# A written-out drain between the attention groups and the expert slots of a fused layer

## What was changed

The last steps of part 1 are no longer run by `step` but written out on each engine. Between their operations stand the first slot steps (eight on PE and on DVE, three on ACT, which has the rest of them right behind). The early table ends right after the choice of group 14, ahead of group 15's maxima; on POOL the transfers of group 14 stand ahead of the power of group 15; the late table begins on DVE after slot step 6 and its turning on PE stands after slot step 7. Two waits on PE get other counts to suit the new order.

```diff
--- before.py
+++ after.py
@@ -315,13 +315,14 @@
 
 
 
-        LAST_LAG = 5
-        STEPS = GROUPS + LAST_LAG
         FIRST = -2
 
-        def run_part1(step):
-            for s in range(FIRST, STEPS):
+        def run_part1(step, end):
+            for s in range(FIRST, end):
                 step(Turn(0, 2, s), s)
+
+        def group(g):
+            return Turn(0, 2, g)
 
         def in_groups(s, lag):
 
@@ -567,8 +568,6 @@
             slots = slot_steps(step2)
 
             def step(t, s):
-                if s == 19:
-                    taken_slots()
                 if in_groups(s, 5):
                     route(t + -5, 1)
                     route(t + -5, 2)
@@ -585,7 +584,20 @@
                 if in_groups(s, 4):
                     route(t + -4, 0)
 
-            run_part1(step)
+            run_part1(step, 18)
+            route(group(13), 1)
+            route(group(13), 2)
+            route(group(13), 3)
+            route(group(14), 0)
+            route(group(14), 1)
+            route(group(14), 2)
+            route(group(14), 3)
+            taken_slots()
+            norm_h2(group(15))
+            route(group(15), 0)
+            route(group(15), 1)
+            route(group(15), 2)
+            route(group(15), 3)
             slots(PEELED2)
             run_part2(step2)
 
@@ -754,7 +766,15 @@
                     add_m(t + -1, 0)
                     add_m(t + -1, 1)
 
-            run_part1(step)
+            run_part1(step, 17)
+            number(group(14))
+            copy_y(group(15))
+            exps(group(15), 0)
+            exps(group(15), 1)
+            slots(2)
+            scale_values(group(15))
+            slots(1)
+            number(group(15))
             slots(PEELED2)
             run_part2(step2)
 
@@ -1096,8 +1116,6 @@
                     mul(t + -1, 5)
                 if s == 2:
                     centre_values()
-                if s == 18:
-                    end_table(0)
                 if in_groups(s, 3):
                     add_read(t + -3)
                     gate_of_h2(t + -3)
@@ -1125,11 +1143,50 @@
                 if in_groups(s, 1):
                     add_tap6(t + -1)
 
-            run_part1(step)
+            run_part1(step, 18)
+            choose_scaled(group(14))
+            place_base(group(13))
+            choose_logits(group(14))
+            choose_top(group(14))
+            choose_is_top(group(14))
+            choose_ramp(group(14))
+            choose_first(group(14))
+            choose_one(group(14))
+            end_table(0)
+            maxima(group(15), 0)
+            place_ranks(group(14))
+            place_base(group(14))
+            maxima(group(15), 1)
+            place_own(group(14))
+            place_sum(group(14))
+            place_rows(group(14))
+            slots(1)
+            divide(group(15))
+            gate_of_m(group(15))
+            slots(2)
+            add_read(group(15))
+            gate_of_h2(group(15))
+            stats_h2(group(15))
+            moments_h2(group(15))
+            add_eps_h2(group(15))
+            slots(1)
+            choose_scaled(group(15))
+            choose_logits(group(15))
+            choose_top(group(15))
+            choose_is_top(group(15))
+            choose_ramp(group(15))
+            choose_first(group(15))
+            choose_one(group(15))
+            slots(1)
+            place_ranks(group(15))
+            place_base(group(15))
+            place_own(group(15))
+            place_sum(group(15))
+            place_rows(group(15))
+            slots(2)
             begin_table(1)
-            slots(4)
+            slots(1)
             end_table(1)
-            dve.wait_ge(table_ready, 2)
             slots(PEELED2)
             run_part2(step2)
 
@@ -1199,7 +1256,7 @@
                           start=True, stop=True).then_inc(y_mm, 1)
 
             def values(g):
-                bank_free([(base_ready, -2), (h2_ready, -1)], g)
+                bank_free([(base_ready, -1 if g.offset == GROUPS - 1 else -2), (h2_ready, -1)], g)
                 pe.wait_ge(mT_ready, g.count(1, 1))
                 if g.offset == 0:
                     pe.wait_ge(values_folded, 2)
@@ -1266,7 +1323,7 @@
             def ranks(g):
 
 
-                bank_free([(h2_ready, 1)], g)
+                bank_free([(h2_ready, 0 if g.offset == GROUPS - 2 else 1)], g)
                 pe.wait_ge(onehot_ready, g.count(1, 1))
                 chosen = onehot[0:HALF, g.of(2)]
                 pe.matmul(rank_out, before_bf[0:HALF, :], chosen, start=True, stop=False)
@@ -1363,8 +1420,6 @@
                     value_means()
                 if in_groups(s, -1):
                     conv(t + 1, 5)
-                if s == 16:
-                    turn_table(0)
                 if in_groups(s, 1):
                     read(t + -1)
                 if in_groups(s, -1):
@@ -1374,8 +1429,21 @@
                 if s == -1:
                     turn_weights()
 
-            run_part1(step)
-            slots(4)
+            run_part1(step, 16)
+            turn_m(group(15))
+            ranks(group(13))
+            turn_table(0)
+            keys(group(15))
+            scores(group(15), 0)
+            ranks(group(14))
+            scores(group(15), 1)
+            values(group(15))
+            slots(3)
+            read(group(15))
+            slots(1)
+            slots(1)
+            ranks(group(15))
+            slots(3)
             turn_table(1)
             slots(PEELED2)
             run_part2(step2)
```

## The computation

```python
h = tok(x)                      # sum over 7 taps of patch * tanh(x @ w[tap])
h = h + attn(layernorm(h))      # y + softmax over the query axis, causal, of y Wq (y Wk)^T, times y Wv
n = layernorm(h)
idx = argmax(n @ Wg + bg)       # one of 8 experts for each token
out = h + relu(n @ W1[idx] + b1[idx]) @ W2[idx] + b2[idx]
```

## Baseline

| | before |
|---|---|
| time, median of 3 runs | 348.03 us (347.92 to 348.3) |
| the profiled execution: time / span | 348.45 us / 346.5 us |
| granted TensorE clock, mean of the span | 0.946 |
| PE, DVE, ACT, POOL busy | 89%, 82%, 64%, 68% |
| POOL, transfers to `routed` (L534) | 64, 67.2 us busy |
| POOL, scatters to the output (L561) | 70, 68.1 us busy |

### Profiler output for the unedited kernel

The page is one execution under the profiler, slowest core; times in us unless marked ns, Lnnn a source line. Parts: engine busy times, 40 slices in busy tenths (PEclk is TensorE's granted clock), DMA queues, the critical chain, the costliest instruction groups (busy, mean ns, idle before and its releaser), DMA issues. The chain is left out here.

```text
span 346.5 us, 6979 instructions
## 1 busy us (share of the span) xinstructions
PE 309.8 (89%) x1711; PEld 226.7 (65%) x1711; DVE 284.9 (82%) x1113; ACT 222.9 (64%) x659; POOL 235.6 (68%) x266
## 2 busy tenths in 40 slices
PE   7989999999999999999999985842999999999940
PEld 5445666766666667657657644531899999999940
DVE  0889899999999999999999998246688888888830
ACT  3668888888888888888888775410344444444410
POOL 4442657787787797787788785517577777777770
PEclk9999999999999999999999998585699999999995
DMA  5881002012102101101000000023045333333210
GB/s 148 242 292 33 8 23 63 24 39 62 39 23 62 41 23 61 48 17 61 17 16 31 18 15 30 30 66 100 31 126 134 109 105 98 104 95 95 69 31 0
DMA packets 28855, 22.77 MB, mean 66 GB/s; under 512 B 4243, under 2 KB 26390, under 8 KB 28688
## 3 DMA queue, kind: packets, MB, share of 16 engines
q1 hardware_dynamic: 24528, 14.03, 14.9%
q0 software_dynamic: 4288, 8.30, 7.2%
HBM read 13.42 MB, written 9.48 MB: 66 GB/s over the span
## 5 line engine op out<-in xcount | busy, mean ns | idle before, releaser
L1175 PE MATMUL conv_bank<-xT,tokw 128*128 128x500 f32 x224 | 107.6, 588 | 0.9 <-ACT xT L607 0.7
L534 POOL DMA_INDIRECT routed<-rows,row_at x64 | 67.2, 1050 | 32.7 <-issue 18.0
L561 POOL DMA_INDIRECT out_dram<-done_rows,tl x70 | 68.1, 973 | 24.8 <-issue 15.3
L773 DVE TENSOR_TENSOR prod<-conv_bank,xT 128x500 f32<-128x500 f32 x112 | 73.7, 669 | 8.3 <-ACT conv_bank L613 8.1
L613 ACT ACTIVATE conv_bank<-conv_bank 128x500 f32<-128x500 f32 x112 | 62.3, 580 | 10.5 <-PE conv_bank L1175 10.4
L527 POOL TENSOR_TENSOR prod<-prod 128x500 f32<-128x500 f32 x48 | 59.1, 1244 | 8.3 <-DVE prod L773 7.1
L1175 PEld LDWEIGHTS conv_bank<-xT,tokw 128*128 128x128 f32 x224 | 37.9, 190 | 25.0 <-issue 22.1
L1040 DVE TENSOR_TENSOR res<-tl,b_s 128x128 f32<-128x128 f32 x70 | 20.6, 294 | 14.5 <-PE conv_bank L1298 6.6
L507 POOL TENSOR_TENSOR norm<-norm,power_s 125x4 f32<-125x4 f32 x16 | 17.2, 1073 | 18.5 <-DVE norm L810 18.4
L710 ACT ACTIVATE xsT<-conv_bank 128x128 f32<-128x128 f32 x27 | 7.5, 277 | 31.9 <-PE conv_bank L1312 31.9
L519 POOL TENSOR_TENSOR rows<-rows,power_s 125x4 f32<-125x4 f32 x16 | 16.8, 1048 | 15.2 <-DVE rows L899 13.9
(11 more groups left out here) (207 smaller groups left out, 748.3 us busy)
## 6 DMA issues: line engine op xcount, KB each, us to landing
tl<-routed SPq DMA_DIRECT2D x70, 65.5 KB, 1.9
x_in<-in_x_dram SPq DMA_DIRECT2D x16, 256.0 KB, 3.1
out_dram<-done_rows,tl POOLq DMA_INDIRECT x70, 2.3
w_s<-in_L_ffn_W_dram SPq DMA_DIRECT2D x1, 1024.0 KB, 6.1
w_s<-in_L_ffn_W_dram SPq DMA_DIRECT2D x2, 512.0 KB, 7.9
b_s<-in_L_ffn_b_dram SPq DMA_DIRECT2D x1, 1024.0 KB, 9.6
routed<-rows,row_at POOLq DMA_INDIRECT x64, 2.3
routed<-padding_rows SPq DMA_DIRECT2D x9, 65.5 KB
```

The source lines that it names most:

```text
L534: pool.indirect_dma_start(out=routed, out_offset=bass.IndirectOffsetOnAxis(ap=row_at[:, g.of(2), j:j + 1], axis=0), in_=rows[:, g.of(2), j ...
L561: pool.indirect_dma_start(out=out_rows, out_offset=bass.IndirectOffsetOnAxis(ap=tl[:, j.of(RING), TOKEN:ROW].bitcast(UINT32), axis=0), in_ ...
L773: dve.tensor_tensor(prod[:, g.of(2), k].rearrange("p (b t) -> p b t", b=PER), w, xT[:, g.of(2), :, k:k + L], ALU.mult).then_inc(conv_mul, 1)
L1175: pe.matmul(bank_of_tap(g, k), tokw[:, k, :], xT[:, g.of(2), :, TAPS - 1:TX], start=True, stop=True).then_inc(conv_mm, 1)
```

## Measured

New time over old: 0.9846, so faster.

| | before | after |
|---|---|---|
| time, median of 4 runs each | 348.16 us (347.92 to 348.5) | 341.65 us (341.26 to 344.64) |
| the profiled execution: time / span | 348.45 / 346.5 us | 341.98 / 340.1 us |
| granted TensorE clock, mean of the span | 0.946 | 0.954 |
| first scatter / last scatter starts at | 248.86 / 337.65 | 242.84 / 331.19 |

The change is faster, by 1.2 to 1.9%: the ratio of the times on record is 0.9846, 95% interval 0.9812 to 0.9879. The difference of these medians is 6.5 us, and their ratio by itself is 0.981. (The 344.64 us run is one of four, and there is no trace of it.)

A forecast was written before the change was run, and what follows sets the result against it. POOL's back-to-back scatters were taken as the bound, so the first scatter's start decides: 244.0 instead of 248.9 us, 4.8 us gained, 0.3 given back at the late table. Sum: 348.0 - 4.5 = 343.5 us, range 341.8 to 345.9.

The forecast's parts named there:

- The bottleneck: Slot loop: POOL's back-to-back scatters, 1.29 us each, set the end: first scatter's start plus about 89 us plus some 9 us.
- the two halves: Drain before the first scatter: group 14's transfers leave group 15's way on POOL; slots 0 to 2 finish before group 15's transfers end.
- The steps in between: Drain: POOL works off group 14 by about 231 us; slots 0 to 2 are done before group 15's transfers end.
- The price inside group 15's chain: Two to four DVE slot steps of 1.05 us and half-clock PE steps put row numbers 1.3 us later, at 238.6.
- The hiccup of 0.3 us at the late table: At the late table, a hiccup may give back 0.3 us of the gain.

## Review

### Why the prediction was right, and which of its terms was off

**The bottleneck: right.** The prediction said that POOL's scatters to the output, back to back, hold the slot loop, so that the end is the start of the first scatter plus a constant. In the changed kernel the 69 steps from the first to the last scatter took 88.35 us, before 88.79 us. Of the 6.4 us by which the profiled span shrank, 6.02 are the first scatter's start (248.86 to 242.84). With POOL's old order put back alone, the first scatter came 2.14 us later, the last 2.24 us later, and the kernel took 344.18 us instead of 341.65, while PE's last matmul moved by only 0.9 us. That is shown, not argued. PE itself finished 8.6 us sooner (its last matmul starts at 324.4 instead of 333.0 us), and 2.2 us of this stand now as a longer queue in front of POOL: the last slot's rows are done 5.8 us before their scatter starts, before 3.6 us.

A second limit lies close below. PE's own step is 1.26 us, POOL's 1.28. Leaving out half of layer 2's matmuls left both as they were (342.04 us), so that this run tells nothing between the two. An estimate from these rows: a POOL that had no cost at all in the 69 steps would gain the 5.8 us of the queue at most, as the last slot's rows are done no sooner.

The Trainium skill, "GPSIMD Engine Reference", section 4 "When to use GPSIMD", says that gathers, scatters and the software generation of DMA descriptors are GpSimd's alone. No run here tries another engine; what the traces show is the price on POOL, mostly 0.97 us and 0.30 us of issue for each such transfer, whether it carries a group's rows or a slot's.

**Why the first scatter came sooner: right, but the two halves are not equal.** The prediction named two: group 14's transfers out of group 15's way on POOL, and slots finished before POOL is free. With the slot steps taken out of the drain, and the early transfers left, POOL was free at 243.2 us and then sat idle for 5.3 us for the first finished slot; the first scatter started at 248.47 us, 0.4 us sooner than before the change, and the time was 348.34 us, level with the kernel before (ratio 1.0029, interval 0.9986 to 1.0071). With the slot steps in (and the early table, which feeds them, ended sooner) and the transfers in the old order, the first scatter started 3.9 us sooner than before (244.98), and with both 6.0 us (242.84). So the main cause of the measured outcome is that finished slots wait for POOL at the moment when it issues its last row transfer: that alone is 3.9 of the 6.0 us. The other 2.1 us come from the older transfers, which no longer put this moment off, and they are had only where the slots are ready. The steps in between came as forecast: POOL had issued group 14's transfers at 231.0 us, and the rows of three slots were done at 242.3 us, 0.2 us before POOL was free.

**The price inside group 15's chain: wrong.** The prediction put 1.3 us of slot steps into the chain up to group 15's row numbers and had them at 238.6 us; they were finished at 236.75 us, 0.6 us sooner than before (237.33) instead of later. This term is mis-sized by 1.9 us. The first scatter was only 1.2 us sooner than forecast (242.84 for 244.0), since POOL began the first transfer 0.87 us after the row numbers were finished, and the four took 5.2 us.

The slot steps hid in idle stretches: from the choice of group 15 to its places DVE took 1.04 us before, idle for 0.85 of them, and 1.04 us after with a whole slot step inside. In the kernel with extra matmuls, whose read also ran at half clock, the way from the second maxima (221.76) to the row numbers (235.01) was 13.25 us with slot steps in it, and before it was 13.36 us (223.80 to 237.16) without. That is no price at all that these traces could show.

The 0.6 us were gained beside them, and the rows before and after add up. The second maxima of group 15 came 0.4 us later (224.18 for 223.80). From there to the first operation behind the read it took 5.43 us instead of 6.86, 1.4 us less, since the read ran at full clock, 1.6 us, where it had run at half clock before, 3.1 us. On POOL 0.4 us were given back: the power of group 15 started at 232.30, right behind the small steps of the late table, 0.5 us after its input was ready (before 0.1 us). The read's clock was no part of the prediction, and this part of the gain is luck as far as it goes. The read ran at full clock in all four traces with slot steps in and no further matmuls, at half clock in both without them, and at half clock in the one with extra matmuls; a link with the slot steps is likely, but not shown.

**The hiccup of 0.3 us at the late table: did not come.** None of POOL's 69 waits between the scatters was over 0.31 us; before, four were longer, up to 0.71 us, and the way from the first to the last became 0.44 us shorter.

**The sum.** Forecast was a gain of 4.5 us and 343.5 us, measured 6.5 us and 341.65 us, just below the low end of 341.8 us. The terms account for it: 1.2 us at the first scatter, 0.3 for the hiccup and 0.44 on the way make 1.9. (By the prediction's own numbers, 248.9 to 244.0 is 4.9 us and not 4.8; that changes nothing.)

How much the change is worth depends also on the kernel before. Side by side once more, the two took 346.26 and 341.72 us, 4.5 us apart. That this is the forecast figure is luck: the forecast started from 348.0 us, and its own terms were off by 1.9 us in the traces. The kernel before stands at 346.1 us in runs with a mean granted clock near 0.957 and at 348.0 in most runs with 0.936 to 0.947; its four runs behind the 6.5 us were all of the latter level. In its trace the clock was at half from 235 to 247 us, just where slot 0 and those behind it made their way to the first scatters. That this stretch is what moves its time is likely, but no trace of a 346.1 us run was there to show it. With the slot steps taken out of the drain the changed kernel had the same three levels, near 346.3, 348.4 and 350.6 us. With them in, those slots stand beside the drain and POOL does not wait for them (a trace with the clock at full from 235 to 240 us, where the other had it at half, has its first scatter at 242.85 us for 242.84), and its eight runs but one lay between 341.24 and 342.06 us.

The Trainium skill, "TensorE: Matmul & The Clock Gate", section "What's actually happening", says that the gate's look at activity runs free of the kernel's start, so that the same kernel can differ from run to run. The traces agree that it differs: of two runs of the changed kernel, one had the clock at 0.50 from 234 to 240 us and the other at 1.00, with the same instructions. That this is the reason no run here shows.

### What to carry to other kernels

Find the engine that is back to back at the end, and ask when it can begin its last long run; here that took two things, its new work ready and its older work out of the way. The first alone brought 3.9 of 6.0 us, the second alone nothing. Steps of the next stage that are put where an engine waits for another one cost the chain next to nothing; price them by the idle time of the very place, not by their own length. When the kernel before has two levels of time, let both kernels run side by side before a difference of 2 us is put down to the change.

### What was not expected of the hardware

- Leaving out half of layer 2's matmuls did not shorten PE's slot step: 1.26 us with and without, though with half left out the trace still shows PE as busy for 19.8 of 20 us. A round over ACT (transposition, 0.31 us, copy of 0.28, 0.13, layer 1's load, 0.54, next transposition) adds up to the same 1.26 us in both; no run changed it.
- In the changed kernel's trace the clock fell to half at 213.1 us, after PE had been idle from 209.8 to 212.1; with the gap filled by matmuls it stayed at full to 225.9 us, and fell there after idle times of 1.05 and 0.55 us on PE behind the values of group 15. But with that gap unfilled the clock stayed at full to 217.3 us in the trace without slot steps in the drain, so that the gap alone does not tell when it falls. The cause was not isolated further.
- The kernel before has levels at 346.1, 348.0 and 350.7 us; the change, which puts slot work into the drain, left seven of eight runs within 0.8 us.
